# One bank of the stored sum is added by VectorE as it leaves PSUM, in place of a TensorE matmul

## The chip, the cores and the metric

The kernel runs on one core of one Trainium2 chip. The metric is the device time of one execution in microseconds; several executions are taken and their median is quoted. A profiled execution is taken besides, and all rows below come from it. Engines are named as the profile names them: PE is TensorE (PEld its weight loads), DVE is VectorE, ACT is ScalarE, POOL is GpSimd, SP is SyncE, which only issues DMAs here.

## What is computed

Two layers on an image of 256 x 256 tokens with 128 channels, all in fp32. Layer 0 is attention along rows. Layer 1 is a state space block: a projection, a 3 x 3 convolution, then a selective scan over the 65,536 tokens in four directions, whose outputs are summed, normalized and projected. The change is in the four scans:

```
def step(h, inp):
    d_t, x_t, B_t, C_t = inp
    dA = jnp.exp(d_t[..., None] * As)
    h = dA * h + (d_t * x_t)[..., None] * B_t[:, :, None, :]
    y = jnp.einsum('bkdn,bkn->bkd', h, C_t)
    return (h, y)
...
inv_y = jnp.flip(out_y[:, 2:4], axis=-1)
wh_y = jnp.transpose(out_y[:, 1].reshape(b, d, w, h), (0, 1, 3, 2)).reshape(b, d, L)
invwh_y = jnp.transpose(inv_y[:, 1].reshape(b, d, w, h), (0, 1, 3, 2)).reshape(b, d, L)
y = out_y[:, 0] + inv_y[:, 0] + wh_y + invwh_y
```

There are 16 states and 256 inner channels. The sum of the last line is made as the directions go: direction 0 stores its output, and each of directions 1, 2 and 3 loads the sum so far, adds its own output and stores the new sum.

## The kernel before

`scans_phase` runs `one_direction(k)` for k = 0 to 3. A direction goes through 128 tiles of 512 tokens, and a tile through 16 steps, one per state n; step i is tile g = i // 16, state n = i % 16. The 256 channels are two halves of 128 partitions. Every engine has its own instruction stream, written out by hand in step order; semaphores tie the streams together, and nothing reorders them. In a step:

- ACT makes `dxb` (the input times B, line 1430, `scale`) and the decay exp(delta A) straight into `h` (line 1441, `decay`), two steps ahead of its own loop index.
- PE turns the input so that tokens lie along the free axis (`turn`, lines 1366 and 1370, into the PSUM tile `db`, two buffers: `turn(i)` waits until scan i-2 has been done, half by half). At loop index i it runs `turn(i + 1)`, then `total(i - 4)`, then whatever preparation of the next tile is due at that place (`due`, tables `PLAN_...`).
- DVE runs the recurrence, one `tensor_tensor_scan` per half (line 1470, two per step, from `db` into `h`). After certain steps it makes pieces of the next tile: `btok` (line 1091), `delta` (line 1097), `dx` (line 1103).
- POOL multiplies the states by C, two states in one instruction (line 1488, `product(p)` takes states 2p and 2p+1 once the scans of state 2p+1 are done), and besides makes some of the `dxb` (line 1500) and the carry between tiles (line 1512).
- PE sums the products over the states into the PSUM tile `py` (`total`, line 1383, eight transposing matmuls). `py` has two banks, one for each half of the tile's tokens. Its first four matmuls of state 15 finish bank 0 (`summed_first`), the last four bank 1 (`summed`).

In directions 1 to 3, SP loads the stored sum of the tile into `yb` (line 1267), and PE adds it to `py` with one identity matmul of 512 columns per bank, right behind `total` of state `ADDED[k][bank]`: states 5 and 9 in direction 1, 7 and 11 in directions 2 and 3 (line 1393). When a tile is summed, ACT copies both banks into `yt` (`leave`, line 1258) at step n = 4 of the next tile, and SP stores them (line 1272) and loads the next `yb`. Before PE writes a bank for the next tile (`total` of state 0), it waits until that bank has left (`y0`, `y1`).

PE at the border between two tiles of directions 2 and 3 therefore runs, in this order: `turn(3)`, `total` of state 14, `dts` of the next tile (line 1031), `turn(4)`, `total` of state 15, `turn(5)`, `total` of state 0 of the new tile.

Of the kernel before, what the change touches and what calls it, by code (L numbers as in the profile page):

```python
# [10 lines left out]
ALU = mybir.AluOpType  # L11
# [24 lines left out]
DMA = 16  # L36
# [821 lines left out]
def scans_phase(nc, sems, xc_tok, xc_own, kept_rows, b_diag, ys, wts, const):  # L858
# [3 lines left out]
    LINES = T // SIDE  # L862
    TILES = TOKENS // T
# [5 lines left out]
    SUBS_ACT = 3  # L869
    STEPS = TILES * D_STATE  # L870
    SKIP = {2: 0, 3: 1}
    ADDED = {1: (5, 9), 2: (7, 11), 3: (7, 11)}
    SKIPPED = 1
    CARRIED = D_STATE // 2
    DIAGONALS = 2
    CARRY_AT = {5: 0, 0: 1}
# [12 lines left out]
    with ExitStack() as stack:  # L889
# [14 lines left out]
        yt = m.sb("s_yt", [P, SUBS, D_INNER])  # L904
        yb = m.sb("s_yb", [P, SUBS, D_INNER])
        db = m.ps("s_db", [P, NDB, HALVES, BANK])
        py = m.ps("s_py", [P, 2, BANK])
# [7 lines left out]
        def lines(t, k):  # L915

            if by_column(k):
                return t.rearrange("(b p w) d -> w p b d", b=JB, p=P)
            return t.rearrange("(i b p) d -> i p b d", b=JB, p=P)
# [16 lines left out]
        def line(k, g, i):  # L936

            return ((TILES - 1 - g) if backwards(k) else g) * LINES + i
# [237 lines left out]
        def one_direction(k):  # L1176
# [41 lines left out]
            def due(engine, g, n):  # L1218

                for at, when in ((g + 1, n), (g + 2, n - D_STATE)):  # L1220
                    if prepares(at) and when in plan(at)[engine]:
                        yield tile(at), plan(at)[engine][when]
# [18 lines left out]
            def prepared(e, g):  # L1241
# [4 lines left out]
                    e.wait_ge(S["btok"], g)  # L1246
                e.wait_ge(S["dx"], g)

            def leave(e, g, bank):

                if bank == 0:
                    e.wait_ge(S["summed_first"], g + 1)
                else:
                    e.wait_ge(S["summed"], (g + 1) * D_STATE)
                if g >= 1:
                    e.wait_ge(S[f"store{(g - 1) % 2}"], LINES * DMA * ((g - 1) // 2 + 1))
                subs = slice(bank * SUBS // 2, (bank + 1) * SUBS // 2)
                e.copy(flat(yt[:, subs, :]), py[:, bank, :]).then_inc(S[f"y{bank}"], 1)  # L1258

            with nc.Block() as block:  # L1260
                @block.sync
                def _(e):
                    def load_before(g):
                        if g >= 1:
                            e.wait_ge(S["added"], g)
                        for i in range(LINES):
                            e.dma_start(yb[:, i * JB:(i + 1) * JB, :], lines(ys[k - 1], k)[line(k, g, i)]).then_inc(S[f"before{g % 2}"], DMA)

                    def store(g):
# [83 lines left out]
                def _(e):  # L1353
# [20 lines left out]
                    def total(i):  # L1374
                        g, n = divmod(i, D_STATE)
                        multiplied(e, i)
                        for j in range(SUBS):
                            if n == 0 and g >= 1 and j % 2 == 0:
                                e.wait_ge(S[f"y{j // 2}"], g)
                            for half in range(HALVES):  # L1380
                                out = py[:, j // 2, (j % 2) * D_INNER + half * P:(j % 2) * D_INNER + (half + 1) * P]
                                first = n == 0 and half == 0 and j % 2 == 0
                                last = e.matmul(out, prod[:, i // TOGETHER % GROUPS_KEPT, i % TOGETHER, half, j * P:(j + 1) * P], const["eye"][:, :], start=first,  # L1383
                                                stop=(n == D_STATE - 1), is_transpose=True, skip_group_check=True)
                            if n == D_STATE - 1 and j == 1:
                                last.then_inc(S["summed_first"], 1)
                        last.then_inc(S["summed"], 1)
                        for bank in range(2):
                            if k and n == ADDED[k][bank]:
                                if bank == 0:  # L1390
                                    e.wait_ge(S[f"before{g % 2}"], LINES * DMA * (g // 2 + 1))
                                subs = slice(bank * SUBS // 2, (bank + 1) * SUBS // 2)
                                last = e.matmul(py[:, bank, :], const["eye"][:, :], flat(yb[:, subs, :]),  # L1393
                                                start=False, stop=False, skip_group_check=True)
                                if bank == 1:
                                    last.then_inc(S["added"], 1)
                        if n == SKIPPED and k in SKIP:
                            half = SKIP[k]
                            if g:
                                e.wait_ge(S[f"xld{g % 2}"], DMA * kept(g))  # L1400
                            for j in range(SUBS):
                                out = py[:, j // 2, (j % 2) * D_INNER + half * P:(j % 2) * D_INNER + (half + 1) * P]
                                last = e.matmul(out, xc[:, g % 2, half, j * P:(j + 1) * P], wts[k]["d_diag"][:, half, :],
                                                start=False, stop=False, skip_group_check=True)
                            last.then_inc(S["skipped"], 1)
# [13 lines left out]
                @block.scalar  # L1419
                def _(e):  # L1420
                    def scale(i):
                        g, n = divmod(i, D_STATE)
                        if n == 0 and prepares(g):
                            prepared(e, g)
                        if i >= NDXB:
                            e.wait_ge(S["db"], 2 * (i - NDXB + 1))
                        for j in range(scaled_subs(k, n)):
                            if on_pool(k, n, j):
                                continue
                            last = e.activation(dxb[:, i % NDXB, j, :], dx[:, g % 2, j, :], ACT.Copy,  # L1430
                                                scale=btok[:, g % 2, 0, j, n:n + 1])
                        last.then_inc(S["scaled"], 1)

                    def decay(i):
                        g, n = divmod(i, D_STATE)
                        if n == 0 and prepares(g):
                            e.wait_ge(S["delta"], g)
                        if g >= 1 and n % CARRIED == 0:
                            e.wait_ge(S["carry"], 2 * (g - 1) + n // CARRIED + 1)
                        for half in range(HALVES):  # L1440
                            last = e.activation(h[:, n, half, later(g)], delta[:, g % 2, half, later(g)], ACT.Exp,  # L1441
                                                scale=wts[k]["a_neg"][:, half, n:n + 1])
                        last.then_inc(S["da"], 1)

                    for i in range(AHEAD):
                        scale(i)
                        decay(i)
                    for i in range(STEPS):
                        g, n = divmod(i, D_STATE)
                        if g >= 1 and n == LAG:  # L1450
                            for bank in range(2):
                                leave(e, g - 1, bank)
                        if i + AHEAD < STEPS:
                            scale(i + AHEAD)
                            decay(i + AHEAD)
                        for coming, stage in due("ACT", g, n):
                            prepare_act(e, k, coming, stage)
                    for bank in range(2):
                        leave(e, TILES - 1, bank)

                @block.vector
                def _(e):
                    for i in range(STEPS):
                        g, n = divmod(i, D_STATE)
                        e.wait_ge(S["da"], i + 1)
                        if g and n % CARRIED == 0:
                            e.wait_ge(S["carry"], 2 * (g - 1) + n // CARRIED + 1)
                        for half in range(HALVES):
                            e.wait_ge(S["db"], 2 * i + half + 1)
                            last = e.tensor_tensor_scan(h[:, n, half, flow], h[:, n, half, flow], db[:, i % NDB, half, flow],  # L1470
                                                        1.0 if g else 0.0, ALU.mult, ALU.add)
                            last.then_inc(S["h"], 1)
                        for coming, stage in due("DVE", g, n):
                            prepare_dve(e, k, coming, stage)

                @block.gpsimd
                def _(e):
# [400 lines left out]
```

## Time and profile before

| | us |
|---|---|
| median of 3 runs | 23960.65 (23960.47 to 23962.95) |
| the profiled execution | 23967.84 |
| its span, first to last instruction | 23966.1 |
| direction 0 (no sum to add) | about 3362 to 8276 |
| direction 1 | about 8316 to 13300 |
| direction 2 | about 13300 to 18290 |
| direction 3 | about 18290 to 23277 |
| PE, DVE, ACT, POOL busy | 97%, 96%, 93%, 85% of the span |

The four scans take 83% of the time. In them all four engines are nearly full, so a busy share tells little by itself; what decides is in which direction which engine is never idle, and, where an engine waits, for whom. The line 1393 matmuls (two records for one matmul) have 786.8 us of busy time, the line 1258 copies 550.2 us.

### The profile page before, as it was taken

How to read it: one execution, taken by the hardware profiler on the slowest of the kernel's cores; microseconds unless marked ns; L12 is line 12 of the kernel's file. 1: busy time of each engine (PE TensorE's matmuls, PEld its weight loads, DVE VectorE, ACT ScalarE, POOL GpSimd, SP SyncE). 2: the span in 40 equal slices, each digit the busy share in tenths (PEclk: the TensorE clock that was granted, in tenths of full speed). 3: DMA queues.
4: the chain of work that ended last, by engine and by line, in shares of the span. 5: the costliest groups of instructions: out<-in, count | busy, mean ns of one | idle time of the engine just before them, and what ended most of it. 6: DMA issues, size and time to landing. Idle time of an engine off the chain costs nothing. (4 is left out here: it accounts for less than half of the span.)

```text
span 23966.1 us, 525513 instructions
## 1 busy us (share of the span) xinstructions
PE 23335.7 (97%) x196556; PEld 21078.4 (88%) x196556; DVE 22919.4 (96%) x23742; ACT 22302.5 (93%) x45967; POOL 20445.1 (85%) x8452
## 2 busy tenths in 40 slices
PE   5997989999999999999999999999999999999999
PEld 2775469999999999999999999999999999999987
DVE  7998889999999999999999999999999999999996
ACT  4997569999999999999999999999999999999986
POOL 3000039999999999999999999999999999999997
PEclk8998999999999999999999999999999999999999
DMA  5222556666666666666666666666666666666665
GB/s 194 60 60 97 177 193 202 204 204 202 205 202 204 198 209 209 209 209 209 209 209 209 204 209 205 210 207 210 207 207 203 209 208 208 209 206 209 207 208 189
DMA packets 4362109, 4665.96 MB, mean 195 GB/s; under 512 B 2370052, under 2 KB 3687336, under 8 KB 4079400
## 3 DMA queue, kind: packets, MB, share of 16 engines
q1 hardware_dynamic: 4359592, 4632.33, 60.2%
q8 instruction: 1589, 26.03, 0.4%
q14 instruction: 928, 7.60, 0.1%
HBM read 4017.56 MB, written 618.14 MB: 193 GB/s over the span
## 5 line engine op out<-in xcount | busy, mean ns | idle before, releaser
L1488 POOL TENSOR_TENSOR s_prod<-s_h,s_cb 128x2048 f32<-128x2048 f32 x4096 | 18802.9, 4632 | 67.9 <-issue 49.9
L1470 DVE TENSOR_TENSOR_SCAN s_h<-s_h,s_db 128x512 f32<-128x512 f32 x16384 | 18429.4, 1197 | 337.2 <-PE s_db L1370 320.3
L1441 ACT ACTIVATE s_h<-s_delta,a_neg 128x511 f32<-128x511 f32 (+1 forms) x16384 | 10895.4, 718 | 0.0
L1383 PE MATMUL s_py<-eye,s_prod 128*128 128x128 f32 x65536 | 8527.4, 273 | 19.4 <-POOL s_prod L1488 17.3
L1430 ACT ACTIVATE s_dxb<-s_dx,s_btok 128x256 f32<-128x256 f32 x18688 | 8334.8, 505 | 37.4 <-PEq L63 37.4
L1370 PE MATMUL s_db<-s_bdiag,s_dx 128*128 128x128 f32 x48640 | 8122.6, 276 | 0.0
L1383 PEld LDWEIGHTS s_py<-eye,s_prod 128*128 128x128 f32 x65536 | 7419.1, 141 | 75.9 <-POOL s_prod L1488 66.6
L1366 PE MATMUL s_db<-eye,s_dxb 128*128 128x128 f32 x41216 | 7253.0, 275 | 64.0 <-ACT s_dxb L1430 42.8
L1370 PEld LDWEIGHTS s_db<-s_bdiag,s_dx 128*128 128x128 f32 x48640 | 6731.8, 192 | 0.0
L1366 PEld LDWEIGHTS s_db<-eye,s_dxb 128*128 128x128 f32 x41216 | 5021.1, 141 | 974.4 <-issue 692.8
L546 POOL COPY a_spread<-a_rden 128x256 f32<-128x256 f32 x256 | 102.5, 400 | 1647.7 <-DVE a_rden L508 1647.7
L1500 POOL TENSOR_SCALAR s_dxb<-s_dx,s_btok 128x256 f32<-128x256 f32 x1920 | 1055.6, 550 | 78.0 <-PE s_db L1370 55.6
L463 ACT ACTIVATE a_sc<-a_sc,a_ntop 128x256 f32<-128x256 f32 x2048 | 1015.7, 500 | 0.0
L1258 ACT COPY s_yt<-s_py 128x512 f32<-128x512 f32 x1024 | 550.2, 589 | 321.4 <-PE s_py L1383 321.4
L854 POOL COPY c_xi<-c_xi 128x1032 f32<-128x1032 f32 x7 | 7.3, 1048 | 933.4 <-ACT c_xi L645 933.4
L1393 PE MATMUL s_py<-s_yb,eye 128*128 128x512 f32 x1536 | 786.8, 594 | 0.0
L846 DVE SCALAR_TENSOR_TENSOR c_acc<-c_xi,w_conv_w,c_acc 128x1024 f32<-128x1024 f32 x576 | 740.1, 1285 | 20.6
L499 DVE SCALAR_TENSOR_TENSOR a_sc<-a_scores,a_bias 128x512 f32<-128x512 f32 x1024 | 657.0, 684 | 72.2 <-PE a_scores L388 43.0
L1097 DVE SCALAR_TENSOR_TENSOR s_delta<-s_dx,s_pr 128x1024 f32<-128x1024 f32 x512 | 618.9, 1209 | 64.5 <-ACT s_dx L1073 64.2
L1070 ACT ACTIVATE s_dx<-s_pr 128x1024 f32<-128x1024 f32 x512 | 521.3, 1018 | 108.7 <-PE s_pr L1031 108.7
L1103 DVE TENSOR_TENSOR s_dx<-s_pr,s_xt 128x1024 f32<-128x1024 f32 x512 | 613.9, 1199 | 2.1 <-PE s_pr L1038 2.1
L529 DVE TENSOR_REDUCE a_ntop<-a_sc 128x8 f32<-128x2048 f32 x256 | 585.2, 2286 | 8.9
(138 smaller groups left out, 16238.7 us busy)
## 6 DMA issues: line engine op xcount, KB each, us to landing
s_cb<-c_rows SPq DMA_DIRECT2D x2048, 1024.0 KB, 5.7
s_bdiag<-b_diag SPq DMA_DIRECT2D x2048, 256.0 KB, 5.2
s_bdiag<-b_diag SPq DMA_DIRECT2D x2048, 192.0 KB, 6.2
s_xt<-xc_tok SPq DMA_DIRECT2D x1024, 256.0 KB, 5.3
y<-s_yt SPq DMA_DIRECT2D x1024, 256.0 KB, 2.8
s_yb<-y SPq DMA_DIRECT2D x768, 256.0 KB, 4.1
xc_tok<-c_ot SPq DMA_DIRECT2D x32, 2048.0 KB, 7.8
s_xc<-xc_own SPq DMA_DIRECT2D x128, 512.0 KB, 8.1
```

The costliest lines, as they stand in the source:

```text
L463: last = e.activation(sc[:, r % 3, h, jb, :], sc[:, r % 3, h, jb, :], ACT.Exp, bias=ntop[:, r % 3, h, jb:jb + 1], accum_out=den[:, r % 2, ...
L499: e.scalar_tensor_tensor(out=sc[:, r % 3, h, :, :], in0=scores[:, h, :].rearrange("p (b k) -> p b k", b=JB), scalar=SCALE, in1=bias[:, :, ...
L846: last = e.scalar_tensor_tensor(out=into, in0=window, scalar=w, in1=into, op0=ALU.mult, op1=ALU.add)
L1366: e.transpose(db[:, i % NDB, half, j * P:(j + 1) * P], dxb[:, i % NDXB, j, half * P:(half + 1) * P], const["eye"][:, :])
L1370: last = e.matmul(db[:, i % NDB, half, j * P:(j + 1) * P], dx[:, g % 2, j, half * P:(half + 1) * P], columns, start=True, stop=True)
L1383: last = e.matmul(out, prod[:, i // TOGETHER % GROUPS_KEPT, i % TOGETHER, half, j * P:(j + 1) * P], const["eye"][:, :], start=first, stop= ...
L1393: last = e.matmul(py[:, bank, :], const["eye"][:, :], flat(yb[:, subs, :]), start=False, stop=False, skip_group_check=True)
L1430: last = e.activation(dxb[:, i % NDXB, j, :], dx[:, g % 2, j, :], ACT.Copy, scale=btok[:, g % 2, 0, j, n:n + 1])
L1441: last = e.activation(h[:, n, half, later(g)], delta[:, g % 2, half, later(g)], ACT.Exp, scale=wts[k]["a_neg"][:, half, n:n + 1])
L1470: last = e.tensor_tensor_scan(h[:, n, half, flow], h[:, n, half, flow], db[:, i % NDB, half, flow], 1.0 if g else 0.0, ALU.mult, ALU.add)
L1488: e.tensor_tensor(prod[:, p % GROUPS_KEPT], h[:, states], columns.unsqueeze(2).to_broadcast([P, TOGETHER, HALVES, T]), ALU.mult).then_inc( ...
L1500: e.tensor_scalar(dxb[:, i % NDXB, j, :], dx[:, g % 2, j, :], btok[:, g % 2, 0, j, n:n + 1], 1.0, ALU.mult, ALU.mult).then_inc(S["scaled_p ...
```

## The change

In directions 1 to 3, the PE matmul that adds the stored sum to bank 0 is gone. Bank 0 now leaves PSUM by DVE, with one `tensor_tensor` of 128 x 512 that adds `yb` as it goes. It stands in DVE's stream behind the scans of n = 3 of the next tile (`SUMMED_AT`), and after the last tile. Bank 1 stays as it was: PE adds, ACT copies. Direction 0 has nothing to add and is the same as before. SP also waits for bank 0 to have left before it loads the next `yb`, a signal that the store just ahead in its queue has already waited for.

```
-    ADDED = {1: (5, 9), 2: (7, 11), 3: (7, 11)}
+    ADDED = {1: (None, 9), 2: (None, 11), 3: (None, 11)}
+    SUMMED_AT = 3
...
+            def added_by_dve(bank):
+
+                return k > 0 and ADDED[k][bank] is None
...
             def leave(e, g, bank):
...
-                e.copy(flat(yt[:, subs, :]), py[:, bank, :]).then_inc(S[f"y{bank}"], 1)
+                if added_by_dve(bank):
+                    e.wait_ge(S[f"before{g % 2}"], LINES * DMA * (g // 2 + 1))
+                    e.tensor_tensor(flat(yt[:, subs, :]), py[:, bank, :], flat(yb[:, subs, :]), ALU.add).then_inc(S[f"y{bank}"], 1)
+                else:
+                    e.copy(flat(yt[:, subs, :]), py[:, bank, :]).then_inc(S[f"y{bank}"], 1)
...
                         for i in range(LINES):
+                            if g >= 1 and added_by_dve(i):
+                                e.wait_ge(S[f"y{i}"], g)
...
-                                if bank == 0:
+                                if bank == 0 or added_by_dve(0):
                                     e.wait_ge(S[f"before{g % 2}"], LINES * DMA * (g // 2 + 1))
...
                             for bank in range(2):
-                                leave(e, g - 1, bank)
+                                if not added_by_dve(bank):
+                                    leave(e, g - 1, bank)
...
                             last.then_inc(S["h"], 1)
+                        if g >= 1 and n == SUMMED_AT and added_by_dve(0):
+                            leave(e, g - 1, 0)
```

DVE in direction 2, two tiles before (the scan of line 1470 is listed under its family's name, SCALAR_TENSOR_TENSOR):

```order
L1097 SCALAR_TENSOR_TENSOR s_delta<-s_dx,s_pr 128x1024
L1470 SCALAR_TENSOR_TENSOR s_h<-s_h,s_db 128x512 x8
L1103 TENSOR_TENSOR s_dx<-s_pr,s_xt 128x1024
L1470 SCALAR_TENSOR_TENSOR s_h<-s_h,s_db 128x512 x24
L1097 SCALAR_TENSOR_TENSOR s_delta<-s_dx,s_pr 128x1024
```

The same place after (the scan is now on line 1483, the added instruction on line 1265):

```order
L1098 SCALAR_TENSOR_TENSOR s_delta<-s_dx,s_pr 128x1024
L1483 SCALAR_TENSOR_TENSOR s_h<-s_h,s_db 128x512 x8
L1104 TENSOR_TENSOR s_dx<-s_pr,s_xt 128x1024
L1483 SCALAR_TENSOR_TENSOR s_h<-s_h,s_db 128x512 x18
L1265 TENSOR_TENSOR s_yt<-s_py,s_yb 128x512
L1483 SCALAR_TENSOR_TENSOR s_h<-s_h,s_db 128x512 x6
```

The 24 scans from state 11 of one tile to state 6 of the next are split 18 and 6, between states 3 and 4, by the instruction that reads bank 0.

PE in direction 2 around state 7, before (a `turn` is lines 1366 and 1370, a `total` line 1383, the add line 1393):

```order
L1383 MATMUL s_py<-eye,s_prod 128x128 x8
L1393 MATMUL s_py<-s_yb,eye 128x512
L1366 MATMUL s_db<-eye,s_dxb 128x128 x2
L1370 MATMUL s_db<-s_bdiag,s_dx 128x128 x2
L1366 MATMUL s_db<-eye,s_dxb 128x128 x2
L1370 MATMUL s_db<-s_bdiag,s_dx 128x128 x2
```

The same place after (`turn` is lines 1377 and 1381, `total` line 1394):

```order
L1394 MATMUL s_py<-eye,s_prod 128x128 x8
L1377 MATMUL s_db<-eye,s_dxb 128x128 x2
L1381 MATMUL s_db<-s_bdiag,s_dx 128x128 x2
L1377 MATMUL s_db<-eye,s_dxb 128x128 x2
L1381 MATMUL s_db<-s_bdiag,s_dx 128x128 x2
```

The matmul of 512 columns between `total` and the next `turn` is gone, and nothing else on PE has moved.

## Rows read from the trace of the kernel before

**Rows 1.** Busy time by stretch: directions 1, 2, 3 (columns in the first line)

```profile
core 0: us, PE busy (x) PEld busy (x) DVE busy (x) ACT busy (x) POOL busy (x), PEclk, DMA share, GB/s
8316.00:13300.00 4984.00, 4984.00 (x41955) 4670.37 (x41954) 4806.68 (x4372) 4942.99 (x9742) 4811.85 (x1749) 1.00 0.65 209
13300.00:18290.00 4990.00, 4978.48 (x42409) 4682.92 (x42409) 4918.62 (x4398) 4841.62 (x9574) 4972.51 (x1809) 1.00 0.65 207
18290.00:23277.00 4987.00, 4974.60 (x42382) 4680.12 (x42381) 4915.82 (x4395) 4831.31 (x9554) 4972.34 (x1807) 1.00 0.66 207
```

**Rows 2.** Timeline, DVE, direction 1: start us, us, what, count, [idle before]

```profile
8424.70 4.55 DVE L1470 TENSOR_TENSOR_SCAN s_h<-s_h,s_db 128x512 f32<-128x512 f32 x4 [0.49 <-PE s_db L1370]
...
8434.81 4.55 DVE L1470 TENSOR_TENSOR_SCAN s_h<-s_h,s_db 128x512 f32<-128x512 f32 x4 [0.84 <-PE s_db L1370]
...
8445.97 18.16 DVE L1470 TENSOR_TENSOR_SCAN s_h<-s_h,s_db 128x512 f32<-128x512 f32 x16
8464.62 4.55 DVE L1470 TENSOR_TENSOR_SCAN s_h<-s_h,s_db 128x512 f32<-128x512 f32 x4 [0.49 <-PE s_db L1370]
```

**Rows 3.** Timeline, DVE, direction 2, one tile and the next one's start

```profile
14309.25 6.78 DVE L1470 TENSOR_TENSOR_SCAN s_h<-s_h,s_db 128x512 f32<-128x512 f32 x6 [0.19 <-PE s_db L1370]
14316.27 1.22 DVE L1097 SCALAR_TENSOR_TENSOR s_delta<-s_dx,s_pr 128x1024 f32<-128x1024 f32 x1 [0.24 <-ACT s_dx L1073]
...
14327.43 20.10 DVE L1470 TENSOR_TENSOR_SCAN s_h<-s_h,s_db 128x512 f32<-128x512 f32 x18
14347.74 6.78 DVE L1470 TENSOR_TENSOR_SCAN s_h<-s_h,s_db 128x512 f32<-128x512 f32 x6 [0.21 <-PE s_db L1370]
```

**Rows 4.** Waits of POOL, directions 2 and 3: total us, times, longest

```profile
POOL s_prod L1488 <- DVE s_h L1470: 3.6, 6, 0.8
```

**Rows 5.** The page's line 1393 group; timeline, PE, direction 1, around one add

```profile
L1393 PE MATMUL s_py<-s_yb,eye 128*128 128x512 f32 x1536 | 786.8, 594 | 0.0
...
8438.05 1.02 PE L1393 MATMUL s_py<-s_yb,eye 128*128 128x512 f32 x2
...
8438.92 0.38 PE L1366 MATMUL s_db<-eye,s_dxb 128*128 128x128 f32 x2
```

**Rows 6.** Timeline, ACT, direction 1: both copies, and what follows

```profile
8462.59 1.07 ACT L1258 COPY s_yt<-s_py 128x512 f32<-128x512 f32 x2 [0.33 <-PE s_py L1383]
8463.55 0.92 ACT L1430 ACTIVATE s_dxb<-s_dx,s_btok 128x256 f32<-128x256 f32 x2
```

**Rows 7.** Two DVE lines with a PSUM input: ns min/median/max, shape

```profile
L1103 DVE TENSOR_TENSOR s_dx<-s_pr,s_xt x512: 1197/1199/1224, 3335.4 to 23228.1; 128x1024 f32<-128x1024 f32 x171
...
L499 DVE SCALAR_TENSOR_TENSOR a_sc<-a_scores,a_bias x1024: 677/681/693, 513.1 to 2225.2; 128x512 f32<-128x512 f32 x171
```

**Rows 8.** Timeline, all engines, direction 2, border between two tiles

```profile
14335.34 9.38 POOL L1488 TENSOR_TENSOR s_prod<-s_h,s_cb 128x2048 f32<-128x2048 f32 x2
...
14344.78 1.09 PE L1383 MATMUL s_py<-eye,s_prod 128*128 128x128 f32 x8
...
14346.86 0.55 PE L1366 MATMUL s_db<-eye,s_dxb 128*128 128x128 f32 x3
...
14348.02 1.04 PE L1383 MATMUL s_py<-eye,s_prod 128*128 128x128 f32 x8
14348.66 1.07 ACT L1258 COPY s_yt<-s_py 128x512 f32<-128x512 f32 x2 [0.63 <-PE s_py L1383]
```

**Rows 9.** Timeline, direction 0: DVE row, and the POOL product that waited for it

```profile
5007.48 17.88 DVE L1470 TENSOR_TENSOR_SCAN s_h<-s_h,s_db 128x512 f32<-128x512 f32 x16
...
5009.93 9.08 POOL L1488 TENSOR_TENSOR s_prod<-s_h,s_cb 128x2048 f32<-128x2048 f32 x2 [0.38 <-issue]
```

**Rows 10.** Timeline, POOL, direction 1: products 5, 6, then 7; direction 2: product 5

```profile
8443.85 9.13 POOL L1488 TENSOR_TENSOR s_prod<-s_h,s_cb 128x2048 f32<-128x2048 f32 x2
...
8453.40 4.58 POOL L1488 TENSOR_TENSOR s_prod<-s_h,s_cb 128x2048 f32<-128x2048 f32 x1
...
14330.34 4.86 POOL L1488 TENSOR_TENSOR s_prod<-s_h,s_cb 128x2048 f32<-128x2048 f32 x1
```

More of the change, by code:

```diff
@@ L1458, in _ @@
                     for bank in range(2):
-                        leave(e, TILES - 1, bank)
+                        if not added_by_dve(bank):
+                            leave(e, TILES - 1, bank)
                 @block.vector
@@ L1472, in _ @@
                             last.then_inc(S["h"], 1)
+                        if g >= 1 and n == SUMMED_AT and added_by_dve(0):
+                            leave(e, g - 1, 0)
                         for coming, stage in due("DVE", g, n):
                             prepare_dve(e, k, coming, stage)
+                    if added_by_dve(0):
+                        leave(e, TILES - 1, 0)
                 @block.gpsimd
```

## The prediction

> **What bounds the kernel now.** I read the busy time by stretch first [rows 1]. Direction 0 is not touched and stays. In direction 1 PE is busy for 4984.00 of 4984.00 us: it is never idle, at a granted clock of 1.00, the upper of its two levels (2.4 GHz). DVE has 177 us to spare there, ACT 41. In directions 2 and 3 PE still shows 12 us idle in each, while POOL is down to 17.5 and 14.7 us, 0.14 and 0.11 a tile. So the two kinds of direction have to be costed apart.
>
> Then I read DVE's timeline. In direction 1 a tile takes 8464.62 - 8424.70 = 39.92 us [rows 2]; DVE waits for PE twice in it, 0.49 us before state 5 and 0.84 before state 9. In direction 2 a tile takes 14347.74 - 14309.25 = 38.49 us [rows 3]; DVE waits 0.19 for PE before state 4 and 0.24 for ACT before `delta`. Directions 2 and 3 run the same code, and their busy times agree within 0.1% [rows 1].
>
> Who releases POOL is in its waits [rows 4]: in directions 2 and 3 its products have waited for DVE's scans 6 times in 256 tiles, 3.6 us in all. It is never kept waiting, and so a tile of 38.49 us is POOL's own work, one product after another. The reader is to see that PE is the bound of direction 1 and POOL that of directions 2 and 3, with the others a few per cent behind.
>
> **What the change removes: one matmul per tile on PE.** From the start of an add to the start of the next matmul 8438.92 - 8438.05 = 0.87 us pass [rows 5]. The page's 1536 records are two for each of 768 matmuls; half of those, 384, are removed, 128 in each of directions 1 to 3.
>
> Direction 1: PE has no idle time, so its tile falls to 39.92 - 0.87 = 39.05 us, if nothing else needs more. ACT: its two copies hold it for 8463.55 - 8462.59 = 0.96 us and it waited 0.33 before them [rows 6]. It keeps one copy, so it needs 39.92 - 0.33 - 0.48 = 39.11, or 0.1 less because ACT's instructions overlap by some 0.1 (the two copies last 1.07, but the next instruction starts after 0.96). DVE: without its two waits, 39.92 - 1.33 = 38.59, and less by 0.28 of gaps too short to be listed (16 scans take 18.16 us there [rows 2]); with the added instruction (0.59, below) 38.90. So the tile ends between 39.05 and 39.11; I take 39.07, a gain of 0.85, and 128 x 0.85 = 109 us. What hides the added DVE instruction are the waits for PE: the 16 scans from 8445.97 end at 8464.13 and their last two, state 4, take 2.23, so state 3 is done at 8461.90, while bank 0 is ready when ACT's copy starts, 8462.59. DVE will wait about 0.7 and work 0.59, 1.28 in all, against 1.33 of waits for PE later in the tile, which then fall away. If that cover were gone, direction 1 would get 0.6 a tile less.
>
> **What it adds: one DVE instruction of 128 x 512 per tile, fp32, one input from PSUM, one from SBUF.** The nearest rows [rows 7]: the same shape with a PSUM input takes 0.68; the same kind with 1024 elements takes 1.20. Consecutive DVE instructions start 0.08 before the end of the one ahead (18 scans of 1.195 in 20.10 [rows 3]), so I take 0.59; bounds 0.58 and 0.68. The Trainium skill, page "VectorE: DVE Perf Modes", has two rules against this: its section on the TRN2 errata gives 691 ns for an fp32 `tensor_tensor` of 512 elements, and its section "The DRAIN you can't avoid" says that the next instruction does not start until the pipe is empty. By those two the price would be an estimated 0.69 and the sum below 26 us higher; the first is near the 0.68 of the trace [rows 7], the overlap of 0.08 [rows 3] speaks against the second.
>
> **What it moves: where DVE waits.** The new instruction stands behind state 3 and waits for bank 0. Behind it in DVE's queue stand the scans of states 4 to 15, and POOL's products wait for those. In directions 2 and 3 this closes a ring, and I follow it with rows:
>
> 1. POOL's row of products 6 and 7 ends at 14335.34 + 9.38 = 14344.72. PE starts `total` of state 14 at 14344.78, right then, and behind it come `dts`, `turn(4)` and `total` of state 15, each without a gap; ACT's copy, which waits for the same half of `total` as DVE will, starts at 14348.66 [rows 8]. That is 3.94 us; I add 0.1 for DVE's reaction with one wait more than ACT has (bounds 0 and 0.2): 4.04. Today DVE is through with state 3 at 14327.43 + 20.10 = 14347.53 [rows 3], 1.1 us before that, and goes on; the wait is new on its path. PE cannot come earlier, since the product sets its start.
> 2. The added instruction: 0.59.
> 3. The scans of states 4 to 11 with `delta` and `dx`: from 14309.25 to the second scan of the row at 14327.43, 14327.43 + 1.11 + 1.195 = 14329.74 [rows 3], so 20.49, less the 0.24 wait for ACT, which falls away when DVE is later: 20.25.
> 4. From that scan to product 5: where POOL did wait for DVE, in direction 0, the second scan of the row ended at 5007.48 + 1.11 + 1.195 = 5009.79 and the product started at 5009.93 [rows 9]: 0.14.
> 5. Products 5, 6 and 7: 8453.40 + 4.58 - 8443.85 = 14.13 in direction 1 [rows 10], where POOL had been waiting. In direction 2 the same stretch is 14344.72 - 14330.34 = 14.38, with starts that lie before the end of the instruction ahead, so that I take the first.
>
> Sum: 4.04 + 0.59 + 20.25 + 0.14 + 14.13 = 39.15 us against 38.49: each tile of directions 2 and 3 gets 0.66 us longer. With the lower ends it is +0.55, with the upper ends (0.2, 0.68, 14.38) +1.1. Over 256 tiles that is 169 us (141 to 282). PE's 0.87 is worth nothing there: it will wait longer for POOL. On ACT the copy that is gone leaves a wait, since bank 1 is ready no earlier than before. SP's added wait is for a signal that its store just ahead has waited for: nothing. `total` of state 0 waits for bank 0; between the signal and it PE has the other half of `total` and `turn(5)`, over 1.2 us if that is as long as `turn(4)`, 14348.02 - 14346.86 [rows 8], and DVE needs 0.1 + 0.68: nothing.
>
> The same ring does not bind in direction 1, which has no `dts` between states 14 and 15, and where PE's own queue, not the product, sets the time of `total`.
>
> **Sum.** -109 + 169 = +60 us. The profiled execution took 23967.84, so it would take 24028; the median before is 7 us lower, 23960.65, and the median after becomes 24021.
>
> **Rivals.**
> - *The ring does not close, and only the sums of work count.* If DVE found bank 0 ready each time, because PE gets ahead by its 0.87, its tile in directions 2 and 3 would be 38.49 - 0.19 - 0.24 + 0.59 = 38.65, or unchanged at POOL's 38.49. Then +41 or 0 there, and -109 in direction 1: 23893 or 23852, faster. It decides at the start of `total` of state 14: if that comes earlier than product 7 allows today. Against it is the 0.06 us between the product's end and that matmul [rows 8]. [...] Chance 0.13.
> - *Direction 1 does not get its 0.87.* ACT has only 41 us of slack there [rows 1]; if PE, 0.87 earlier behind state 5, has to wait for ACT's `dxb` or for DVE's late scans of states 4 to 8, the gain is lost again, and the loss of 169 stands alone: 24130. Against it: ACT keeps one copy less per tile. Chance 0.12.
> - *The change does not do what it says*: excluded by the instruction order, where the matmul is gone and the DVE instruction there.
> - *My forecast*, PE faster in direction 1 and the ring in directions 2 and 3: 0.75, with a range of its own from 23991 (the lower ends, +30) to 24110 (+150; all upper ends at once, +178, I hold for unlikely).
>
> **How the numbers follow.** A measurement of this kernel can tell 0.2%, 48 us, from no change. Of my forecast, with +60 and ends of +30 and +150, about two thirds lie above 48 us; with the second rival that makes 0.61 for slower. Faster is the first rival, 0.13. Within 0.2% is the rest, 0.26. The range from 23970 to 24110 leaves out the first rival and the upper part of the second.
>
> **What would show it.** Right: tiles of about 39.07 us in direction 1 and 39.15 in directions 2 and 3; in these a wait of about half a microsecond of DVE's new row for PE's line of `total`, and POOL's products waiting for DVE's scans about 0.6 us once a tile, which they never do today; in direction 1 hardly any wait of DVE for `db`. Wrong: tiles of directions 2 and 3 that stay at 38.5 (the ring is not closed), POOL idle elsewhere than before product 5, or direction 1 still at 39.9 with PE or ACT without idle time.

## The result and the profile after

The changed kernel takes 24020.74 us (median of 10 runs, 24018.71 to 24026.2), the kernel before 23961.86 beside it (10 runs, 23958.36 to 23969.14): a ratio of 1.0024, 95% interval 1.0015 to 1.0033. It is slower by 59 us, or 0.24%.

The two kinds of direction moved against each other. As means over more than 110 tiles each, from the starts of the added instruction (of before, from the scans), a tile of direction 1 went from 39.92 to 39.05 us, a tile of directions 2 and 3 from 38.47 to 39.14. Over the tiles that is 128 x -0.867 = -111 and 256 x 0.664 = +170, together +59 (differences of the unrounded means).

Busy time by stretch of the changed kernel, directions 1, 2 and 3 (columns as in [rows 1]):

```profile
8316.00:13200.00 4884.00, 4884.00 (x41773) 4634.86 (x41772) 4855.76 (x4503) 4884.00 (x9633) 4820.24 (x1752) 1.00 0.67 213
13200.00:18290.00 5090.00, 5019.41 (x42284) 4670.44 (x42281) 4997.33 (x4541) 4794.36 (x9473) 4996.48 (x1814) 1.00 0.64 204
18300.00:23300.00 5000.00, 4928.84 (x41529) 4585.32 (x41528) 4908.10 (x4460) 4706.10 (x9303) 4907.01 (x1782) 1.00 0.65 204
```

In direction 1 ACT, which had 41 us to spare [rows 1], is now as full as PE: both are busy for 4884.00 of 4884.00 us. In directions 2 and 3 no engine is full any more: POOL, which bounded them, has 94 and 93 us idle, PE 71; before, it was 17.5 and 14.7, and 12 [rows 1]. That fits a ring, a loop of waits through several engines that closes once a tile: no engine is full, and yet nothing can go faster.

DVE's timeline in direction 1, from one added instruction (line 1265) to the next:

```profile
8414.36 0.67 DVE L1265 TENSOR_TENSOR s_yt<-s_py,s_yb 128x512 f32<-128x512 f32 x1
8414.94 6.76 DVE L1483 TENSOR_TENSOR_SCAN s_h<-s_h,s_db 128x512 f32<-128x512 f32 x6
...
8437.55 15.65 DVE L1483 TENSOR_TENSOR_SCAN s_h<-s_h,s_db 128x512 f32<-128x512 f32 x14
8453.31 0.69 DVE L1265 TENSOR_TENSOR s_yt<-s_py,s_yb 128x512 f32<-128x512 f32 x1
```

The waits for `db` of [rows 2] are gone. The brackets list no wait of the added instruction either, but the rows show a short one: the 14 scans end at 8437.55 + 15.65 = 8453.20, and it starts 0.11 after that, where an instruction that does not wait starts 0.08 before the end of the one ahead. (These two, early in the direction, are 38.95 us apart; the mean is 39.05.) In direction 2, against [rows 3]:

```profile
14327.81 0.69 DVE L1265 TENSOR_TENSOR s_yt<-s_py,s_yb 128x512 f32<-128x512 f32 x1 [0.61 <-PE s_py L1394]
14328.42 6.77 DVE L1483 TENSOR_TENSOR_SCAN s_h<-s_h,s_db 128x512 f32<-128x512 f32 x6
...
14346.24 20.10 DVE L1483 TENSOR_TENSOR_SCAN s_h<-s_h,s_db 128x512 f32<-128x512 f32 x18
14366.95 0.69 DVE L1265 TENSOR_TENSOR s_yt<-s_py,s_yb 128x512 f32<-128x512 f32 x1 [0.61 <-PE s_py L1394]
```

DVE reaches the added instruction at 14366.34 and waits 0.61 us for bank 0; a tile is 14366.95 - 14327.81 = 39.14 us. The waits of directions 2 and 3 in sum (total us, times, longest):

```profile
DVE s_yt L1265 <- PE s_py L1394: 161.1, 252, 7.1
POOL s_prod L1505 <- DVE s_h L1483: 156.3, 253, 1.5
PE s_db L1377 <- DVE s_h L1483: 82.3, 501, 0.2
PE s_py L1394 <- POOL s_prod L1505: 4.0, 2, 2.5
PEld s_py L1394 <- POOL s_prod L1505: 5.0, 2, 2.7
```

The same list of before, for the weight loads of `total`:

```profile
PEld s_py L1383 <- POOL s_prod L1488: 54.9, 242, 2.7
```

DVE waits for PE once a tile, and POOL's product for DVE once a tile, where it did so 6 times before [rows 4]. PE's `turn` waits for DVE's scans twice a tile, a line that the list of before does not have. The last two lines did not fit: the predicted ring closes where PE's `total` waits for POOL's product. The weight loads of `total` did so nearly once a tile before, and do so twice in 252 tiles now. (The line of the matmuls themselves tells nothing here, as the list leaves out short waits; before, it had 4.) The place itself, direction 2, all engines:

```profile
14348.64 4.57 POOL L1505 TENSOR_TENSOR s_prod<-s_h,s_cb 128x2048 f32<-128x2048 f32 x1 [0.63 <-DVE s_h L1483]
...
14353.62 9.11 POOL L1505 TENSOR_TENSOR s_prod<-s_h,s_cb 128x2048 f32<-128x2048 f32 x2
14354.03 12.30 DVE L1483 TENSOR_TENSOR_SCAN s_h<-s_h,s_db 128x512 f32<-128x512 f32 x11
...
14354.98 0.39 PE L1381 MATMUL s_db<-s_bdiag,s_dx 128*128 128x128 f32 x2
14355.28 0.55 PE L1377 MATMUL s_db<-eye,s_dxb 128*128 128x128 f32 x3
...
14356.76 1.02 PE L1404 MATMUL s_py<-s_yb,eye 128*128 128x512 f32 x2
14357.62 0.38 PE L1377 MATMUL s_db<-eye,s_dxb 128*128 128x128 f32 x2
...
14362.91 0.39 PE L1381 MATMUL s_db<-s_bdiag,s_dx 128*128 128x128 f32 x2
14363.13 1.04 PE L1394 MATMUL s_py<-eye,s_prod 128*128 128x128 f32 x8
14364.10 1.13 PE L1032 MATMUL s_pr<-s_low,w_dt_w 9*128 9x512 f32 x4
```

Product 7 ends at 14353.62 + 9.11 = 14362.73; `total` of state 14 starts at 14363.13, 0.40 us later, and 0.22 after the two matmuls in front of it, which is what two such matmuls take wherever PE does not wait. So PE is late by itself. Going back along PE's rows, the last one with a gap ahead is the second half of the `turn` at 14355.28, 0.30 after the row ahead instead of 0.22. That half waits for the second scan of state 14, the first of the row of 11: it ended at 14354.03 + 1.195 = 14355.22. From there PE works without a gap, its remaining add of bank 1 (14356.76, 0.86) and `dts` (14364.10, 1.06) included, to the first half of `total` of state 15, for which DVE waits at 14366.95. This is a second ring, without POOL: DVE 27.41 from the added instruction to that scan's end (14355.22 - 14327.81), 0.06 to PE, 11.67 on PE: 39.14 in sum. The last three experiments tell it from the predicted one.

### The profile page after: what moved, and what is told of

The parts are those of the page before. It is cut to its first block and busy times, and to the rows that moved or that the text cites. A ratio compares the mean times of both kernels' runs of the same rounds, so it can differ in the third digit from the quotient of the medians.

```text
span 24018.6 us, 524361 instructions
## 1 busy us (share of the span) xinstructions
PE 23268.9 (97%) x195788; PEld 20973.7 (87%) x195788; DVE 23086.1 (96%) x24126; ACT 22110.7 (92%) x45583; POOL 20459.4 (85%) x8452
## 5 line engine op out<-in xcount | busy, mean ns | idle before, releaser
L1377 PE MATMUL s_db<-eye,s_dxb 128*128 128x128 f32 x41216 | 7346.2, 277 | 185.9 <-DVE s_h L1483 104.3
L1377 PEld LDWEIGHTS s_db<-eye,s_dxb 128*128 128x128 f32 x41216 | 4902.9, 141 | 1188.0 <-issue 633.2
L1517 POOL TENSOR_SCALAR s_dxb<-s_dx,s_btok 128x256 f32<-128x256 f32 x1920 | 934.3, 487 | 76.5 <-PE s_db L1381 54.1
L1267 ACT COPY s_yt<-s_py 128x512 f32<-128x512 f32 x640 | 362.5, 587 | 391.8 <-PE s_py L1394 391.7
L1032 PE MATMUL s_pr<-s_low,w_dt_w 9*128 9x512 f32 x2048 | 578.0, 641 | 0.4 <-DVE s_btok L1092 0.4
```

What stands on the lines that cost most here:

```text
L1377: e.transpose(db[:, i % NDB, half, j * P:(j + 1) * P], dxb[:, i % NDXB, j, half * P:(half + 1) * P], const["eye"][:, :])
L1517: e.tensor_scalar(dxb[:, i % NDXB, j, :], dx[:, g % 2, j, :], btok[:, g % 2, 0, j, n:n + 1], 1.0, ALU.mult, ALU.mult).then_inc(S["scaled_p ...
```

## The experiments

Edits are against the changed kernel; tiles are means over more than 100 tiles.

**Each half of the change alone.**

```
-    ADDED = {1: (None, 9), 2: (None, 11), 3: (None, 11)}
+    ADDED = {1: (None, 9), 2: (7, 11), 3: (7, 11)}      # e1
+    ADDED = {1: (5, 9), 2: (None, 11), 3: (None, 11)}   # e2
```

> The change in direction 1 alone; directions 2 and 3 are as before. Theory (PE, with ACT just behind it, bounds direction 1, and DVE's waits there hide the added instruction): tiles of direction 1 fall from 39.92 to 39.05 us, 128 x 0.87 = 111 us, and directions 2 and 3 keep their 38.48: 23851 us, 0.9954 of before. Rival (the change costs a little in each direction alike, a third of +59 us in each): 23981 us.

> The change in directions 2 and 3 alone. Theory (a ring through POOL's product 7, PE's border, DVE's new instruction and product 5): tiles of directions 2 and 3 at 39.14 us, 256 x 0.66 = +169 us, direction 1 at its 39.92: 24131 us, 1.0070 of before. Rival (a little in each direction alike): 24001 us.

Direction 1 alone: 23857.35 us, ratio to before 0.9956 (0.9942 to 0.9969); tiles 39.06 and 38.47. Directions 2 and 3 alone: 24132.37, ratio 1.0071 (1.0058 to 1.0084); tiles 39.92 and 39.14. The gain of 105 and the loss of 170 are separate and add up, to +64 against the +59 of both together.

**The same instruction one state later, and one earlier, in directions 2 and 3.**

```
-    SUMMED_AT = 3
+    SUMMED_AT = {0: 3, 1: 3, 2: 4, 3: 4}     # e3
+    SUMMED_AT = {0: 3, 1: 3, 2: 2, 3: 2}     # e4
...
-                        if g >= 1 and n == SUMMED_AT and added_by_dve(0):
+                        if g >= 1 and n == SUMMED_AT[k] and added_by_dve(0):
```

> The change, with DVE's new instruction behind the scans of state 4 instead of 3 in directions 2 and 3; direction 1 keeps 3. Theory (the cost is the 0.61 us that DVE waits for bank 0 once a tile, not its work): the scan of state 4 takes 2.2 us, so bank 0 is ready when DVE comes, and the tile falls to 39.14 - 0.61 = 38.53, near POOL's own 38.47; with the gain of direction 1 23866 us, 0.9960 of before, faster than both. Rival 1 (the work of the added instruction, or its reading of PSUM, is what costs): 24021 as with state 3. Rival 2 (bank 0 now leaves 1.6 us later, and PE's total of state 0 has to wait for it): 39.1 to 39.2 us a tile again, 24021 to 24040.

> The change, with DVE's new instruction behind the scans of state 2 instead of 3 in directions 2 and 3. Theory (the ring): one state more, 2.22 us of scans, lies between bank 0 and product 5, so DVE waits longer by that and the tile grows to 39.14 + 2.22 = 41.36 us; 24021 + 256 x 2.22 = 24589 us. Rival (the sums of work on each engine decide, and a wait of DVE is made good elsewhere): 24021 us.

One state later: 23855.73 us, ratio 0.9956 (0.9944 to 0.9969), tiles of directions 2 and 3 38.465, as before the change. DVE's two added instructions there, and in a second fence PE's wait for the bank that leaves later (directions 2 and 3):

```profile
14314.86 0.67 DVE L1265 TENSOR_TENSOR s_yt<-s_py,s_yb 128x512 f32<-128x512 f32 x1
...
14353.33 0.67 DVE L1265 TENSOR_TENSOR s_yt<-s_py,s_yb 128x512 f32<-128x512 f32 x1
```

```profile
PE s_py L1394 <- DVE s_yt L1265: 106.6, 252, 0.6
```

DVE does the same work and waits for nothing. In exchange `total` of state 0 now waits 0.42 us a tile for the bank, and this costs nothing. So the 0.59 us of work is free, and what costs is the wait. The work is free because it fits into what DVE had waited before: inside direction 2, away from the borders between directions, DVE was busy for 4598.36 of 4650 us before (first row, columns as in [rows 1]) and is now, beside POOL, for all of them (second row):

```profile
13450.00:18100.00 4650.00, 4649.20 (x39650) 4374.64 (x39649) 4598.36 (x4111) 4523.67 (x8946) 4650.00 (x1693) 1.00 0.65 208
...
13450.00:18100.00 4650.00, 4596.39 (x39409) 4350.23 (x39408) 4650.00 (x4233) 4465.28 (x8825) 4650.00 (x1693) 1.00 0.65 208
```

One state earlier: 24584.32 us, ratio 1.0259 (1.0244 to 1.0275), tiles 41.36.

```profile
14341.08 0.69 DVE L1265 TENSOR_TENSOR s_yt<-s_py,s_yb 128x512 f32<-128x512 f32 x1 [2.83 <-PE s_py L1394]
...
14382.43 0.69 DVE L1265 TENSOR_TENSOR s_yt<-s_py,s_yb 128x512 f32<-128x512 f32 x1 [2.83 <-PE s_py L1394]
```

The wait is 2.83, 2.22 more, and the tile 2.22 longer: two scans more stand behind it, and every bit of it reaches the end.

**PE's add left out, with ACT's copy kept (e5).** Bank 0 lacks the stored sum here.

```
             def added_by_dve(bank):
-                return k > 0 and ADDED[k][bank] is None
+                return False
...
-                                if bank == 0 or added_by_dve(0):
+                                if bank == 0 or ADDED[k][0] is None:
```

> The matmul that adds to bank 0 is left out in directions 1 to 3, and ACT copies both banks as before: the stored sum is missing in bank 0 of the output. PE's relief alone, without DVE's instruction and without ACT's relief. Theory (in direction 1 ACT is the next bound, with only 0.33 to 0.45 us to spare a tile; in directions 2 and 3 POOL is): 39.47 to 39.59 us a tile in direction 1, no change in 2 and 3, 23904 to 23920 us. Rival 1 (in direction 1 PE alone counts): 39.05, 23851 us. Rival 2 (PE, the busiest engine by its share of 97%, bounds all three directions): 23962 - 384 x 0.87 = 23628 us.

23904.6 us, ratio 0.9976 (0.9966 to 0.9985). Direction 1's tile is 39.47: PE's 0.87 alone is worth 0.45. The stretch of direction 1 shows why:

```profile
8316.00:13200.00 4884.00, 4859.11 (x41326) 4584.18 (x41325) 4753.89 (x4331) 4884.00 (x9653) 4763.00 (x1733) 1.00 0.68 211
```

With two copies ACT is busy without a break and PE idle for 25 us. In directions 2 and 3 the tile is 38.46: PE's 0.87 is worth nothing there.

**`dts` of the next tile one state later on PE, in directions 2 and 3 (e6).**

```
         PLAN_BACK = {
-            "PE": {2: "dts", 9: "turnd"},
+            "PE": {3: "dts", 9: "turnd"},
```

> The change, with dts of the next tile behind total of state 15 instead of behind total of state 14 in directions 2 and 3; DVE's instruction stays behind state 3. Theory (the ring): dts, 1.06 us on PE, drops out of the way from product 7 to bank 0; that is more than the 0.61 DVE waits, so the tile falls to 38.53 us, and the time to 23857 to 23870 us. Rival 1 (dts is not in the ring): 24021 us. Rival 2 (the later dts delays ACT's copy of bank 1, and PE's total of state 0 behind it): the tile stays above 38.8, over 23930 us.

23917.94 us, ratio 0.9981 (0.9973 to 0.999); tiles 38.72. This was a miss by some 50 us. DVE's rows in direction 2:

```profile
14357.27 0.66 DVE L1265 TENSOR_TENSOR s_yt<-s_py,s_yb 128x512 f32<-128x512 f32 x1
...
14364.82 1.22 DVE L1098 SCALAR_TENSOR_TENSOR s_delta<-s_dx,s_pr 128x1024 f32<-128x1024 f32 x1 [0.20 <-ACT s_dx L1074]
```

The wait for bank 0 is gone, so `dts` was on its path; but `exp` and `log` follow `dts`, and now `delta` waits 0.20 for them: by these rows the path closes 0.42 lower, through another row of DVE. No experiment tested that.

**DVE only copies bank 0, PE keeps both adds (e7).**

```
-    ADDED = {1: (None, 9), 2: (None, 11), 3: (None, 11)}
+    ADDED = {1: (5, 9), 2: (7, 11), 3: (7, 11)}
...
             def added_by_dve(bank):
-                return k > 0 and ADDED[k][bank] is None
+                return k > 0 and bank == 0
...
-                    e.wait_ge(S[f"before{g % 2}"], LINES * DMA * (g // 2 + 1))
-                    e.tensor_tensor(flat(yt[:, subs, :]), py[:, bank, :], flat(yb[:, subs, :]), ALU.add).then_inc(S[f"y{bank}"], 1)
+                    e.tensor_copy(flat(yt[:, subs, :]), py[:, bank, :]).then_inc(S[f"y{bank}"], 1)
...
-                                if bank == 0 or added_by_dve(0):
+                                if bank == 0:
```

> PE keeps adding to both banks, as before; DVE, behind state 3, only copies bank 0 out of PSUM, without a second input. Theory (the place in DVE's queue costs, not the addition): directions 2 and 3 at 39.1 us a tile, +166 us; direction 1 stays at PE's 39.92, no gain; 24128 us. Rival 1 (the addition's second input from SBUF costs): 23962 to 24000 us. Rival 2 (ACT's relief of one copy gains in direction 1 by itself): 24128 - 57 = 24071 us.

24131.54 us, ratio 1.0071 (1.0057 to 1.0084); tiles 39.92 and 39.14, as with directions 2 and 3 changed alone. DVE in direction 2:

```profile
14357.56 0.69 DVE L1264 COPY s_yt<-s_py 128x512 f32<-128x512 f32 x1 [0.61 <-PE s_py L1393]
```

Same duration, same wait, same loss without any addition. That PE has its matmul at state 7 back makes no difference there.

**One POOL scaling per tile given to ACT, with the change in direction 1 alone (e8).**

```
-    ADDED = {1: (None, 9), 2: (None, 11), 3: (None, 11)}
+    ADDED = {1: (None, 9), 2: (7, 11), 3: (7, 11)}
...
-    POOLED = {0: (4, 8, 12), 1: (2, 6, 10, 14), 2: (0, 4, 6, 10), 3: (0, 4, 6, 10)}
+    POOLED = {0: (4, 8, 12), 1: (2, 6, 10, 14), 2: (4, 6, 10), 3: (4, 6, 10)}
```

> The change in direction 1 alone, and in directions 2 and 3 one of POOL's four scalings per tile (state 0, 0.45 us) goes to ACT, which waits about 1.1 us a tile there. Theory (POOL's own work sets 38.47 us a tile in directions 2 and 3, with DVE at 38.0 behind it): tiles of 38.05 to 38.25 us there, 23857 less 60 to 110 us: 23747 to 23797 us. Rival (PE, which shows only 0.1 us idle a tile there, is as much the bound): 38.4 us or more, 23837 us or more.

23800.08 us, ratio 0.9932 (0.9918 to 0.9945): the fastest of all, 57 below the same kernel with POOL's scaling kept, just outside what was expected. That POOL bounded these two directions before is borne out, but only 0.22 of its 0.45 us a tile came through. `delta` waits 0.24 for ACT in each tile, as it did before the change [rows 3]:

```profile
14312.66 1.22 DVE L1098 SCALAR_TENSOR_TENSOR s_delta<-s_dx,s_pr 128x1024 f32<-128x1024 f32 x1 [0.24 <-ACT s_dx L1074]
...
14350.92 1.22 DVE L1098 SCALAR_TENSOR_TENSOR s_delta<-s_dx,s_pr 128x1024 f32<-128x1024 f32 x1 [0.24 <-ACT s_dx L1074]
```

38.26 us apart. What changed is PE. Inside direction 2 it is busy without a break, while DVE and POOL have 29 and 19 us to spare:

```profile
13450.00:18100.00 4650.00, 4650.00 (x39873) 4391.36 (x39872) 4620.99 (x4134) 4583.26 (x9117) 4631.35 (x1582) 1.00 0.66 209
```

The busy share alone would not show it, since PE had 4649.20 of 4650 there before as well: its records overlap, and short waits vanish between them. But the weight loads' wait for a product, 242 times before, is listed 4 times here. So PE is the new bound as far as these views tell; less work on PE was not tried on top.

**Which ring: PE's stretch shortened, POOL's shortened, both.** Directions 2 and 3. In the first and third, three quarters of bank 1 lack the stored sum.

```
-                                last = e.matmul(py[:, bank, :], const["eye"][:, :], flat(yb[:, subs, :]),
+                                wide = P if k > 1 else P * SUBS
+                                last = e.matmul(py[:, bank, 0:wide], const["eye"][:, :], flat(yb[:, subs, :])[:, 0:wide],   # e9, e11
...
-    POOLED = {0: (4, 8, 12), 1: (2, 6, 10, 14), 2: (0, 4, 6, 10), 3: (0, 4, 6, 10)}
+    POOLED = {0: (4, 8, 12), 1: (2, 6, 10, 14), 2: (4, 6, 10), 3: (4, 6, 10)}   # e10, e11
```

> The changed kernel with a narrower PE matmul in directions 2 and 3: the stored sum goes into 128 of bank 1's 512 columns, not into all (three quarters of bank 1 lack it). PE gets 0.65 us shorter per tile at state 11, behind the point where it last waits for DVE and ahead of total of states 14 and 15. Theory A (as predicted: product 7's end sets total of state 14, so the ring runs through POOL's products): nothing changes, 39.14 us a tile, 24021 us. Theory B (from the trace after: PE has work without a gap from its last wait for DVE to total of state 15, and product 7 is done 0.40 us before it is wanted, so the ring runs DVE, PE, DVE): PE comes 0.40 earlier, until the product binds, 38.74 us a tile, and 24021 - 256 x 0.40 = 23919 us; at least some 50 us below 24021.

> The changed kernel with one POOL scaling per tile (state 0) given to ACT in directions 2 and 3. POOL has that scaling between products 5 and 7, 0.45 us. Theory A (the ring runs through products 5, 6, 7): the ring gets 0.45 shorter, 38.69 us a tile, 24021 - 115 = 23906 us. Theory B (the ring runs from DVE through PE's unbroken work to DVE): product 7 is only earlier by what nobody waits for, 39.14 us a tile, 24021 us, within 20.

> Both edits together: the narrow add of bank 1 (three quarters of bank 1 lack the stored sum) and one POOL scaling per tile given to ACT, in directions 2 and 3. Theory B: PE is 0.65 earlier and product 7 is 0.40 + 0.45 ahead, so the whole 0.65 counts, down to DVE's own work, which is 38.42 (32 scans of 1.112, 1.12 each for delta and dx, 0.59): 38.45 to 38.5 us a tile, some 23850 us. Theory A: as the POOL edit alone, 23906 us.

POOL's stretch shortened: 24025.67 us, ratio to before 1.0026 (1.0016 to 1.0036), tiles 39.14: nothing gained. All engines in direction 2:

```profile
14350.75 13.63 POOL L1505 TENSOR_TENSOR s_prod<-s_h,s_cb 128x2048 f32<-128x2048 f32 x3 [0.70 <-DVE s_h L1483]
...
14365.24 1.04 PE L1394 MATMUL s_py<-eye,s_prod 128*128 128x128 f32 x8
...
14369.06 0.69 DVE L1265 TENSOR_TENSOR s_yt<-s_py,s_yb 128x512 f32<-128x512 f32 x1 [0.61 <-PE s_py L1394]
```

Product 7 now ends at 14364.38, 0.86 before `total` of state 14, and DVE's wait is the same 0.61. The ring that decides does not run through POOL.

PE's stretch shortened: 23953.85 us, ratio 0.9996 (0.9987 to 1.0005), 67 below the changed kernel; tiles 38.86. All engines in direction 2, from one added instruction to the next:

```profile
14332.17 0.69 DVE L1265 TENSOR_TENSOR s_yt<-s_py,s_yb 128x512 f32<-128x512 f32 x1 [0.36 <-PE s_py L1394]
...
14353.00 4.56 POOL L1506 TENSOR_TENSOR s_prod<-s_h,s_cb 128x2048 f32<-128x2048 f32 x1 [0.30 <-DVE s_h L1484]
...
14357.98 9.12 POOL L1506 TENSOR_TENSOR s_prod<-s_h,s_cb 128x2048 f32<-128x2048 f32 x2
...
14367.16 1.09 PE L1394 MATMUL s_py<-eye,s_prod 128*128 128x128 f32 x8
...
14371.04 0.69 DVE L1265 TENSOR_TENSOR s_yt<-s_py,s_yb 128x512 f32<-128x512 f32 x1 [0.34 <-PE s_py L1394]
```

PE caught up with the product: `total` starts 0.06 after it ends at 14367.10, and the weight loads' wait for it is listed once a tile again, 252 times. So here the predicted ring is the tight one, and its length can be read: 20.83 from the added instruction to product 5, 14.10 to the end of product 7, 3.94 to the next added instruction, 38.87. I had expected 38.74 from the slack of 0.40; 0.28 came, since PE starts 0.06 after a product that it waits for, and from there to the added instruction it took 3.88 us instead of 3.82.

Both: 23880.74 us, ratio 0.9965 (0.9952 to 0.9977); tiles 38.56, and DVE's wait for the bank is listed once in directions 2 and 3 together. With the second ring shortened, the POOL edit that had been worth nothing brings 73 us; I had expected some 30 more. The 0.06 to 0.11 a tile that is missing can be read from the rows of DVE and PE in direction 2:

```profile
14339.71 20.10 DVE L1484 TENSOR_TENSOR_SCAN s_h<-s_h,s_db 128x512 f32<-128x512 f32 x18
...
14355.19 0.39 PE L1381 MATMUL s_db<-s_bdiag,s_dx 128*128 128x128 f32 x2
14355.42 0.55 PE L1377 MATMUL s_db<-eye,s_dxb 128*128 128x128 f32 x3
...
14359.85 0.69 DVE L1265 TENSOR_TENSOR s_yt<-s_py,s_yb 128x512 f32<-128x512 f32 x1
```

The 18 scans end at 14359.81 and the added instruction starts 0.04 after that, not 0.08 before: DVE still loses 0.12 a tile to bank 0. After the shorter add PE catches up with DVE once more. The second half of `turn(3)`, at 14355.42, waits for the second scan of state 1, the 14th of the row, which ends at about 14355.36. So the second ring closes through a later scan, at 38.56.

## Why the prediction was right, and where it was not

Time, sign and the share of each part came out as forecast: 24021 against 24020.74, direction 1 39.05 (forecast 39.07), directions 2 and 3 39.14 (39.15). The last agreement is in part luck, as the ring that was followed is not the one that decides.

**Direction 1** held. PE's 0.87 came through in full, and the sum for ACT, 39.01 to 39.11 with one copy, lies right beside it: ACT has no idle time left, and which of the two would bind first is not shown. That the gain needs both, the matmul off PE and the copy off ACT, is shown by the kernel that only drops the matmul, 0.45 of 0.87 (e5), and by the one that only takes the copy off ACT, 0 (e7). So the second rival fell because ACT lost a copy, as the prediction argued. One step missed in a harmless way: DVE was to wait 0.7 for bank 0 there; the rows show 0.11.

**The cost of the instruction** held: 0.61 from the start of the added instruction to the next scan in direction 2, 0.58 in direction 1, for 0.59. The Trainium skill, page "VectorE: DVE Perf Modes", section "The TRN2 errata", gives 691 ns for an fp32 `tensor_tensor` of 512 elements; the recorded duration here is 692 ns in the median, but the next instruction starts 0.08 before that is over, as in the rows that the prediction used.

**Directions 2 and 3.** That the wait behind state 3 costs, and not the work, held: moved by one state it costs nothing (e3) or 2.22 more (e4), and a plain copy costs as much as the add (e7). That PE's 0.87 at state 7 is worth nothing there held too (e5, e7), since PE still waits for DVE behind that place.

What failed is in step 1: "PE cannot come earlier, since the product sets its start." In the trace of before the product did set it: `total` of state 14 starts 0.06 after the product's end [rows 8]. But PE had little to spare there. The two matmuls in front of it,

```profile
14344.38 0.39 PE L1370 MATMUL s_db<-s_bdiag,s_dx 128*128 128x128 f32 x2
```

take 0.22 without a wait, to 14344.60, and `total` starts at 14344.78: a margin of 0.18. When everything that DVE feeds is shifted, PE's own rows shift as well, and PE, working without a gap from its last wait for a scan, arrives 0.40 later than the product. The prediction gave PE no ring of its own. The ring that it followed, read where it binds (e9), is 38.87 and not 39.15. Of the 0.28 that it was too long, 0.15 lie between the added instruction and product 5 (20.98 forecast, 20.83 measured: mostly the wait for ACT, which costs 0.32 from start to start (14316.27 - 14314.83, less the usual 1.11 [rows 3]) and was taken out as the 0.24 of the bracket, and POOL, which starts 0.08 after the scan and not 0.14), 0.10 in the reaction of DVE, which needs no more than ACT did (3.94), 0.03 in the products. By the right length of that ring alone the loss would have been 256 x 0.40 = 102, and the change would have come out even, as e9 does. The second ring, DVE, PE and back, is 0.27 longer than that, and the errors of the first made up for it.

Two smaller things. The idle time of [rows 1] in directions 2 and 3, which the prediction read as 0.14 and 0.11 us a tile of POOL and 12 us of PE, lies at the borders between the directions: inside direction 2 (13450 to 18100 us, in the experiment one state later) POOL was busy for 4650.00 of 4650.00 us and PE for 4649.20. That POOL and not PE was the bound follows from the experiments, as PE's relief brought nothing (e5) and POOL's 0.22 a tile (e8). And all upper ends at once make 282 - 109 = +173, not +178; nothing hangs on it.

The first rival, that only sums of work count, fell: no engine is full in directions 2 and 3, and the tile is 0.66 longer. By the Trainium skill, page "Perfetto Trace Analysis", section "Identifying the Most-Contended Engine", the engine of highest occupancy is to be optimized first, and for TensorE the busy share of its matmuls is called a poor measure of how near it is to its limit. The runs agree for directions 2 and 3: PE's matmuls were busy there for 4978 of 4990 us and POOL for 4973 [rows 1], and PE's relief brought nothing (e5), POOL's 57 us (e8).

## What to carry to other kernels

Price an instruction that is moved to another engine by the wait at its new place and by what is queued behind it: the same 0.6 us of work cost nothing, 0.66 or 2.89 us a tile, one state apart. When a wait closes a ring, look for every path that leads back to it, add up each, and take the longest; that one link had no slack before does not make it the tight one after. And before counting the relief of a full engine, read the next fullest: here the gain needed both PE and ACT to lose work.

## What the hardware showed beyond that

A DVE copy of 128 x 512 fp32 out of PSUM took 0.69 us, as long as the add with a second input from SBUF, so the addition itself was free. PE's wait at which the second ring closes, 0.30 for 0.22 at 14355.28, is in no idle bracket; reading the starts of successive rows found it. The list of waits gave the hint: PE's weight loads no longer waited for the products, and PE's `turn` waited for DVE.
